# Graph network in two residual blocks on one core: set-up with edges loaded from two queues, weight products moved ahead and bias parts split in place

## The chip, the cores and the metric

The kernel runs on one core of a Trainium2 chip. The metric is the device time of one execution in microseconds (us), the median of several runs. A core has a matrix engine (PE, TensorE, whose weight loads the profile lists apart as PEld), a vector engine (DVE), a scalar engine (ACT), a general one (POOL, GpSimd) and a queue engine that only issues transfers (SP). SP, ACT and POOL can all issue DMA transfers; the profile writes their issue instructions as SPq, ACTq and POOLq. Engines wait for each other on semaphores, which this kernel places by hand.

## The reference

There are N = 50000 nodes with D = 128 features, and E = 12500 edges, sorted by target node, each of one of R = 8 types.

```
x = layernorm(x + L0(x))
x = layernorm(x + L1(x))

L0: h = x @ W_emb + b_emb
    norm[edge] = 1 / (number of edges of one type at the edge's target)
    for l in 0, 1:
        W[r] = sum_b w_coe[l][r, b] * bases[l][b]          # 4 bases
        agg  = segment_sum((h[src] @ W[etype]) * norm, dst)
        h    = relu(batchnorm_l(agg + h @ self_loop[l]))
L1: Wr[r] = sum_b comp[r, b] * basis[b]                     # 20 bases, 128 x 128 each
    y = sum_r mean over incoming edges of type r of x[src] @ Wr[r]  +  x @ root + bias1
    out = graph attention of y (4 heads, softmax over a node's incoming edges and itself)
```

Most nodes have no incoming edge. For those the result is a dense chain of small products; only nodes with edges need gathered rows.

## The kernel before

**Tiles.** The edges lie in T = 98 tiles of 128, the last with 84. They are worked in 25 groups of four tiles (the last has two). The dense chain for all nodes runs in sub-tiles of 3 x 128 nodes, k = -2 to NSUB + 4, each step called `dense(k)` on every engine. A list `ITEMS`, made by `schedule()`, fixes for all engines how many dense steps follow each group: in layer 0 three per group for the first twelve steps and then one, 13 between layers 0 and 1, and so on. It is fixed when the program is built; an engine that waits does not take a later dense step in the meantime.

**Set-up.** SP issues eight edge loads (lines 357 to 362): `dst`, `src`, `etype` and `dst` moved by one, each as a block of 97 rows of 512 bytes and a tail of 84 or 83 elements. They fill `ei` (part of `G`) and count up `edges_loaded`. Then SP issues three loads of `x` (192 KB each, line 372). ACT waits for all eight (line 881), issues the 16 weight loads of `LOAD_LIST` (line 883) and then `comp` and `basis` in four blocks (lines 886 and 887). DVE waits for all eight edge loads too (line 1073), makes flags, one-hot masks and indices (lines 1074 to 1099), counts edges per type (1103 to 1125), makes the coefficients of layer 0 (1137 to 1145), splits them into three bf16 parts (1151, 1154), and then folds batch norm into weights and biases (1158 to 1213). `dense_weights` reaches 7 at line 1213. PE combines the types' weights (line 641: eight products with an ACT copy of each, line 943), and after that makes the products of `W_emb` and `root` with the other weights (lines 644 to 650).

**Biases.** The bias rows of layer 0 (`BRV`) and of all layers (`BR`) are needed as bf16 parts on several partitions. DVE splits them on partition 0 (lines 1151 to 1198). SP carries the parts over to `B3` and, through `bv_d` in DRAM, to `BVH` (lines 411, 414 and 418). PE waits for that (`bias_ready`, at the end of its set-up), and SP does, before either goes into the loop.

**The loop of layer 0.** Step s runs from -1 to 25. PE transposes group s + 1 (source rows `g3` in `G`, line 710; target rows `xd3` in `XD`, line 723), makes the messages of group s (lines 734 to 750), its rows (762, 764) and the way back of group s - 1 (775), and then the dense steps. The coefficients come from DRAM (`cb_d`, line 426) into a ring of three buffers in `CBM`; the first two buffers lie on the set-up's weights, and so does the third.

**POOL's order.** POOL issues, in this order and each as an indirect transfer of 128 rows: first gathers of groups 0 to 11 (96, line 555), 98 scatters of slot numbers to `sm_d` (line 569), a wait for these, for `flags_stored` and for `relation_done`, the first gathers of groups 12 to 24 (100), look-ups of six groups (24, line 581), and then the gathers of layer 1 from `h_d` (line 555 again). It begins when DVE has set the indices (`indices_ready`, line 1097).

**Layer 1, layer 2, attention** follow, with the dense steps between them, and at the end 98 scatters of rows to `out` (line 611).

Of the kernel before, what the change touches and what calls it, by code (L numbers as in the profile page):

```python
# [6 lines left out]
def gnn_program(nc, x, src, dst, etype, W_emb, b_emb, bases, w_coe, self_loop, bn_gamma, bn_beta,  # L7
# [9 lines left out]
    P = 128  # L17
# [41 lines left out]
    with ctx:  # L59
# [3 lines left out]
        def sem(name):  # L63
            return ctx.enter_context(nc.semaphore(name))
# [11 lines left out]
        bv_d = dram("bv_d", (3 * B, D), bf16)  # L76
# [8 lines left out]
        def places(buf, rows, widths):  # L85
# [30 lines left out]
        BVH = sb("BVH", [8 * B, D], bf16)  # L116
        A8 = sb("A8", [P, 2 * H])
# [31 lines left out]
        PAIRS = [(i, j) for i in range(3) for j in range(3) if i + j < 4]  # L149
# [8 lines left out]
        (Wemb, rt, gbb, attb, wcb, slf, sc, vt, wT, wbc, BR, BRV, Cm, IM, tmp, FBC, fld, bs, bn4) = places(  # L158
            CBM, P, [D, D, D, 2 * D, 2 * R * B, 2 * D, 2 * D, 2 * D, 2 * D, 2 * P, BRW, B * D, P, D, D, 2 * T, 2 * T, 2 * B * D, 8 * D])
# [8 lines left out]
        rest_c, rest_b = OH[:, 0:B * P], F[0:1, BRW:BRW + B * D]  # L168
        BRH = [a.bitcast(bf16) for a in (OH[0:1, B * P:B * P + 256], OH[0:1, B * P + 256:B * P + 512], Q1[0:1, 3 * BRW // 2:3 * BRW // 2 + 256])]
        B3h = Q1[0:1, 0:3 * BRW // 2].bitcast(bf16)  # L170
        bsp = F[0:1, 0:BRW]
# [39 lines left out]
        parts_ready, bias_parts, bias_parts_stored = sem("parts_ready"), sem("bias_parts"), sem("bias_parts_stored")  # L211
        weight_products, act_weights, dve_weights = (sem(n) for n in ("weight_products", "act_weights", "dve_weights"))
        dense_weights, dense_products, bias_ready = (sem(n) for n in ("dense_weights", "dense_products", "bias_ready"))
# [141 lines left out]
        def _(sp):  # L355
            sp.wait_ge(edge_tiles_set, 1)
            for k, a in enumerate((dst, src, etype)):
                sp.dma_start(ei[0:T - 1, k * P:(k + 1) * P],
                             a[0:LE].rearrange("(t e) -> t e", e=P)).then_inc(edges_loaded, 16)
                sp.dma_start(ei[T - 1:T, k * P:k * P + TAIL], a[LE:E].unsqueeze(0)).then_inc(edges_loaded, 16)  # L360
# [26 lines left out]
            for q in range(XRING):  # L387
                load_x(q)

# [13 lines left out]
            sp.wait_ge(parts_taken, 9)  # L403
            sp.dma_start(wr_d, SR).then_inc(parts_stored, 16)
            sp.wait_ge(parts_stored, 16)
            for j in range(PART):
                sp.dma_start(cut(Wr[j * IP:(j + 1) * IP, :], D), wr_d[j * R:(j + 1) * R, :].rearrange("r (i o) -> i r o", o=D)
                             ).then_inc(parts_moved, 16)
            sp.wait_ge(dve_weights, 5)
            for k in range(3):  # L410
                sp.dma_start(B3[k:k + 1, :], B3h[:, k * BRW:(k + 1) * BRW]).then_inc(bias_ready, 16)
            sp.wait_ge(bias_parts, 3)
            for k in range(3):
                sp.dma_start(bv_d[k * B:(k + 1) * B, :].rearrange("b f -> (b f)").unsqueeze(0), BRH[k]).then_inc(bias_parts_stored, 16)
            sp.wait_ge(bias_parts_stored, 3 * 16)
            for i in range(3):
                n = 3 if i < 2 else 2
                sp.dma_start(BVH[3 * i * B:(3 * i + n) * B, :], bv_d[0:n * B, :]).then_inc(bias_ready, 16)
            sp.wait_ge(bias_ready, (3 + 3) * 16)
# [28 lines left out]
            def before(l, s):  # L448
# [71 lines left out]
        def _(g_):  # L520
# [9 lines left out]
            g_.affine_select(out=ident[:, :], in_=ident[:, :], compare_op=ALU.not_equal, fill=1.0, base=0,  # L530
                             pattern=[[-1, P]], channel_multiplier=1).then_inc(ident_ready, 1)
            g_.iota(iota_i[:, :], pattern=[[P, T]], base=0, channel_multiplier=1)
# [86 lines left out]
        def _(pe):  # L619
# [15 lines left out]
            pe.wait_ge(bases_loaded, 2 * PART * 16)  # L635
            nc.tensor.transpose(BK[4][0:PART * NB, 0:PART * R], CB, ident[0:PART * R, 0:PART * R]).then_inc(bases_combined, 1)
            pe.wait_ge(parts_taken, 1)
            for q in range(8):
                if q >= 4:
                    pe.wait_ge(parts_taken, q - 2)  # L640
                nc.tensor.matmul(BK[1 + q % 4][0:PART * R, :], CT, BT[:, q * 512:(q + 1) * 512], start=True, stop=True).then_inc(bases_combined, 1)
            pe.wait_ge(parts_taken, 9)
            pe.wait_ge(act_weights, 2)
# [3 lines left out]
            pe.wait_ge(dve_weights, 1)  # L647
            nc.tensor.matmul(BK[2][:, D:2 * D], wbc[:, 0:P], slf[:, 0:D], start=True, stop=True)
            nc.tensor.matmul(BK[3][:, :], wbc[:, 0:P], bs[:, 0:B * D], start=True, stop=True)
            nc.tensor.matmul(BK[2][:, 3 * D:4 * D], wbc[:, P:2 * P], gw[:, :], start=True, stop=True).then_inc(weight_products, 1)  # L650
            pe.wait_ge(dve_weights, 3)
# [7 lines left out]
            pe.wait_ge(bias_ready, (3 + 3) * 16)  # L659
# [66 lines left out]
            def messages(l, g):  # L726
# [153 lines left out]
        def _(act):  # L880
            act.wait_ge(edges_loaded, 8 * 16)
            for dst_ap, src_ap in LOAD_LIST:
                act.dma_start(dst_ap, src_ap).then_inc(weights_loaded, 16)
            act.wait_ge(blocks_zeroed, 1)
            for j in range(PART):
                act.dma_start(CB[j * R:(j + 1) * R, j * NB:(j + 1) * NB], comp).then_inc(bases_loaded, 16)
                act.dma_start(cut(BT[j * NB:(j + 1) * NB, :], D), basis[:, j * IP:(j + 1) * IP, :]).then_inc(bases_loaded, 16)
# [50 lines left out]
            nc.scalar.copy(wT[:, :], BK[0][:, 0:2 * D]).then_inc(act_weights, 1)  # L938
            act.wait_ge(bases_combined, 1)
            nc.scalar.copy(CT, BK[4][0:PART * NB, 0:PART * R]).then_inc(parts_taken, 1)  # L940
            for q in range(8):
                act.wait_ge(bases_combined, q + 2)
                nc.scalar.copy(SR[:, q * 512:(q + 1) * 512], BK[1 + q % 4][0:PART * R, :]).then_inc(parts_taken, 1)
            act.wait_ge(dve_weights, 1)
            nc.scalar.activation(vt[:, :], vt[:, :], ACT.Sqrt).then_inc(act_weights, 1)
# [119 lines left out]
        def _(v):  # L1065
# [53 lines left out]
            for r in range(1, R):  # L1119
                o = slice(r * P, (r + 1) * P)  # L1120
                link(nc.vector.scalar_tensor_tensor(out=wq, in0=CNT[:, o], scalar=0.0, in1=nrm, op0=ALU.is_equal, op1=ALU.mult))
                link(nc.vector.tensor_tensor(nrm, wq, CNT[:, o], ALU.max))
            link(nc.vector.tensor_reduce(inv, Q1.rearrange("p (r e) -> p e r", e=P), AX.X, ALU.add))
# [5 lines left out]
            v.wait_ge(weights_loaded, LOADS * 16)  # L1129
            nc.vector.tensor_copy(nrm_late, nrm)  # L1130
            nc.vector.tensor_copy(wcb1[:, :], wcb[0:T, R * B:2 * R * B])
# [26 lines left out]
            nc.vector.tensor_copy(wbc[:, 0:P], bemb[:, 0:1].broadcast_to([P, P]))  # L1158
            nc.vector.tensor_copy(wbc[:, P:2 * P], b1c[:, 0:1].broadcast_to([P, P]))
            nc.vector.tensor_scalar_add(vt, bnv, BN_EPS).then_inc(dve_weights, 1)  # L1160
# [9 lines left out]
            nc.vector.tensor_tensor(cut(BRV, D), cut(BK[3][:, :], D), bc_mid(sc[:, 0:D], B), ALU.mult)  # L1170
            nc.vector.tensor_tensor(M[0][:, :], BK[2][:, 0:D], sc[:, 0:D], ALU.mult)
            nc.vector.tensor_copy(M[2][:, :], BK[2][:, 2 * D:3 * D])
            nc.vector.tensor_tensor(BR[:, OFF_B0:OFF_B0 + D], BK[2][:, D:2 * D], sc[:, 0:D], ALU.mult)
            nc.vector.tensor_copy(BR[:, OFF_B1:OFF_B1 + D], vt[:, D:2 * D])
            nc.vector.tensor_tensor(attb[:, 0:D], attS[:, :], attb[:, D:2 * D], ALU.add)
# [5 lines left out]
            for a, m, to in ((ident[:, :], 0, A8[:, 0:H]), (ident[:, :], 1, A8[:, H:2 * H]), (gbb, 0, C8[:, 0:H]), (gbb, 0, C8[:, H:2 * H])):  # L1181
                link(nc.vector.tensor_tensor(tmp, a, attb[:, m * D:(m + 1) * D], ALU.mult))
                link(nc.vector.tensor_reduce(to, cut(tmp, HD), AX.X, ALU.add))

            nc.vector.tensor_scalar(Cm, ident[:, :], -1.0 / P, None, ALU.add).then_inc(dense_weights, 1)
            nc.vector.tensor_tensor(IM, M[2][:, :], ident[:, :], ALU.add).then_inc(dense_weights, 1)
# [5 lines left out]
            split(BRH, BRV[0:1, :], rest_b, bias_parts)  # L1192
            link(nc.vector.tensor_copy(B3h[:, 0:BRW], BR[0:1, :]))
            nc.vector.tensor_tensor(bsp, BR[0:1, :], B3h[:, 0:BRW], ALU.subtract).then_inc(dve_weights, 2)
            v.wait_ge(dve_weights, 3)
            link(nc.vector.tensor_copy(B3h[:, BRW:2 * BRW], bsp))
            link(nc.vector.tensor_tensor(bsp, bsp, B3h[:, BRW:2 * BRW], ALU.subtract))
            link(nc.vector.tensor_copy(B3h[:, 2 * BRW:3 * BRW], bsp))
            v.sem_inc(dve_weights, 2)
# [356 lines left out]
```

## Time and profile before

| | us |
|---|---|
| median of three runs | 1438.52 (1437.14 to 1441.67) |
| the profiled execution | 1437.54 |
| its span | 1435.8 |
| edges landed, DVE begins | 17.11 |
| POOL's first gather | 24.45 |
| PE's first transpose of the loop | 95.30 |
| POOL's last first gather issued | 449.84 |
| POOL's first gather of layer 1 | 483.06 |

All times in a row of a trace are us from the start of the span. A timeline row has: start, duration, engine, line, operation, tile written and tile read, shapes, how often (xN: that many in a row, the duration covers all), and in brackets the idle time ahead of it with what ended it; "issue" is time in which the engine waited for nothing that the profile shows.

### The profile page before, as it was taken

Reading aid. Unit: us, or ns where it says so; the run is one execution under the profiler, and the core shown is the slowest. Engines: PE = TensorE matmul, PEld = TensorE weight load, DVE = VectorE, ACT = ScalarE, POOL = GpSimd, SP = SyncE. Lnnn points to the kernel's source line nnn. Section 1 sums busy time; section 2 is a strip of 40 time slices with the busy share of each in tenths; the row PEclk is TensorE's granted clock in tenths of the full one; section 3 lists DMA queues with packets and bytes.
Section 4 is the critical chain, followed back from the end, with each engine's and each line's share of the span. In section 5 each row is a group of like instructions: output and inputs, shape, how many; then the busy total and the mean of one; then the engine's idle time right before and its main releaser. Section 6 shows DMA issues by size and latency. Waiting matters only on the chain. (4 is left out here: it accounts for less than half of the span.)

```text
span 1435.8 us, 20336 instructions
## 1 busy us (share of the span) xinstructions
PE 1175.0 (82%) x5814; PEld 777.8 (54%) x5814; DVE 985.7 (69%) x2623; ACT 722.7 (50%) x1977; POOL 876.9 (61%) x805
## 2 busy tenths in 40 slices
PE   0459959979999989999999889999999788339760
PEld 0036746646655766666665645555556566237650
DVE  5657726646655569989999777667665688679760
ACT  0216747756455877877778822222222578404330
POOL 5777777767777777778720077770000777506775
PEclk9969989989999999999999899999999799559995
DMA  5646758757877456667775322222211233103321
GB/s 124 121 147 201 182 113 183 181 168 217 260 243 214 151 155 199 211 207 219 221 226 187 108 74 60 59 61 62 52 50 44 76 101 113 60 22 89 100 66 34
DMA packets 192394, 192.47 MB, mean 134 GB/s; under 512 B 30652, under 2 KB 153445, under 8 KB 192044
## 3 DMA queue, kind: packets, MB, share of 16 engines
q1 hardware_dynamic: 163588, 167.00, 39.7%
q0 software_dynamic: 25184, 21.18, 5.9%
q10 hardware_dynamic: 3512, 2.99, 1.0%
q8 instruction: 49, 0.80, 0.2%
q14 instruction: 61, 0.50, 0.1%
HBM read 142.59 MB, written 66.19 MB: 145 GB/s over the span
## 5 line engine op out<-in xcount | busy, mean ns | idle before, releaser
L555 POOL DMA_INDIRECT G<-l_d,slot_i x98 | 102.6, 1046 | 175.1 <-issue 175.1
L555 POOL DMA_INDIRECT G<-y_d,slot_i x98 | 114.7, 1171 | 122.4 <-issue 122.4
L750 PE MATMUL BK<-CBM,V 128*128 128x512 f32 (+1 forms) x400 | 180.0, 593 | 0.0
L742 PE MATMUL BK<-CBM,V 128*128 128x512 f32 (+1 forms) x400 | 172.3, 584 | 0.0
L1261 DVE TENSOR_TENSOR CBM<-CBM,EW 128x2048 f32<-128x2048 f32 (+1 forms) x50 | 112.4, 2248 | 76.0 <-ACT EW L952 64.6
L1304 DVE TENSOR_TENSOR_SCAN EW<-FLG,EW,BK 128x512 f32<-128x512 uint8 x96 | 120.5, 1255 | 58.7 <-PE BK L750 32.8
L670 PEld LDWEIGHTS BK<-KC,pT 128*128 128x128 f32 x782 | 107.0, 199 | 77.1 <-issue 67.2
L611 POOL DMA_INDIRECT out<-CBM,lead_i x98 | 98.4, 1004 | 82.3 <-ACT CBM L1056 52.8
L670 PE MATMUL BK<-KC,pT 128*128 128x129 f32 x782 | 116.0, 286 | 33.1 <-DVE Z L1238 33.1
L1280 DVE SCALAR_TENSOR_TENSOR CBM<-TYP,EW 128x512 f32<-128x512 uint8 (+1 forms) x200 | 122.9, 678 | 27.7 <-PE BK L742 26.8
L555 POOL DMA_INDIRECT G<-in_x,src_i x98 | 111.1, 1133 | 34.3 <-issue 29.6
L555 POOL DMA_INDIRECT XD<-in_x,lead_i x98 | 113.6, 1159 | 29.9 <-issue 29.9
L555 POOL DMA_INDIRECT G<-h_d,slot_i x98 | 112.2, 1144 | 29.8 <-issue 29.8
L928 ACT ACTIVATE Z<-Z,small 128x128 f32<-128x128 f32 x391 | 127.2, 392 | 0.0
L742 PEld LDWEIGHTS BK<-CBM,V 128*128 128x128 f32 x400 | 76.2, 191 | 92.6 <-issue 75.9
L569 POOL DMA_INDIRECT sm_d<-G,lead_i x98 | 108.0, 1102 | 29.9 <-issue 29.9
L581 POOL DMA_INDIRECT slot_i<-sm_d,src_i x98 | 106.9, 1091 | 29.9 <-issue 29.9
L963 ACT ACTIVATE EW<-EW,b2c 128x512 f32<-128x512 f32 (+1 forms) x25 | 17.8, 713 | 207.5 <-DVE EW L1304 207.5
L1238 DVE SCALAR_TENSOR_TENSOR Z<-BK,small,bcB 128x128 f32<-128x128 f32 x391 | 113.2, 345 | 12.4 <-DMA out<-Z 7.7
L750 PEld LDWEIGHTS BK<-CBM,V 128*128 128x128 f32 x400 | 74.5, 191 | 87.0 <-issue 86.5
L693 PE MATMUL BK<-xT,M 128*128 128x384 f32 (+1 forms) x262 | 112.8, 514 | 0.2
L699 PE MATMUL BK<-hT,M 128*128 128x384 f32 (+1 forms) x262 | 110.4, 505 | 0.0
(313 smaller groups left out, 2558.2 us busy)
## 6 DMA issues: line engine op xcount, KB each, us to landing
CBM<-cb_d SPq DMA_DIRECT2D x48, 1024.0 KB, 7.3
XB<-in_x SPq DMA_DIRECT2D x130, 192.0 KB
out<-Z SPq DMA_DIRECT2D x130, 192.0 KB, 2.1
xs_d<-G SPq DMA_DIRECT2D x24, 256.0 KB, 7.0
hT_d<-EW SPq DMA_DIRECT2D x24, 256.0 KB
h_d<-EW SPq DMA_DIRECT2D x24, 256.0 KB
EW<-hT_d SPq DMA_DIRECT2D x24, 256.0 KB, 3.8
EW<-xs_d SPq DMA_DIRECT2D x24, 256.0 KB, 7.5
```

The source lines that it names most:

```text
L555: g_.indirect_dma_start(out=to[:, t, :], out_offset=None, in_=table, in_offset=bass.IndirectOffsetOnAxis(ap=idx[:, t:t + 1], axis=0), boun ...
L569: g_.indirect_dma_start(out=sm_d, out_offset=bass.IndirectOffsetOnAxis(ap=lead_i[:, t:t + 1], axis=0), in_=iota_i[:, t:t + 1], in_offset=None,
L670: nc.tensor.matmul(bank[:, t * (D + 1):(t + 1) * (D + 1)], pT[q % 3][:, t * D:(t + 1) * D], KC[:, :], start=True, stop=True)
L693: nc.tensor.matmul(BK[5][:, 0:n * D], M[0][:, :], xT[q % 3][:, 0:n * D], start=True, stop=True).then_inc(h1_made, 1)
L699: nc.tensor.matmul(BK[6][:, 0:n * D], M[1][:, :], hT[q % 2][:, 0:n * D], start=True, stop=True).then_inc(h2_made, 1)
L742: last = nc.tensor.matmul(u, V[2][:, r * D:(r + 1) * D], TYPED[q % 3][:, r % B * 512:r % B * 512 + c], start=False, stop=(r == R - 1))
L750: last = nc.tensor.matmul(u, V[l][:, b * D:(b + 1) * D], cb[:, b, :], start=False, stop=(b == B - 1))
L928: last = nc.scalar.activation(o, o, ACT.Copy, scale=rs2[q % 2][:, t:t + 1])
L1238: last = nc.vector.scalar_tensor_tensor(out=Z[y][:, t * D:(t + 1) * D], in0=norm_bank(q)[:, t * (D + 1):t * (D + 1) + D], scalar=rs1[q % 2 ...
L1261: nc.vector.tensor_tensor(cb, cb, bc_mid(XT[n % 2][:, 0:c], B), ALU.mult).then_inc(coefs_applied, 1)
L1280: nc.vector.scalar_tensor_tensor(out=TYPED[q % 3][:, r % B * 512:r % B * 512 + c], in0=TYP[g % 2][:, 0:c], scalar=float(r), in1=HM[:, 0:c] ...
L1304: nc.vector.tensor_tensor_scan(SUM[n % 2][:, 0:c], FLG[:, t0 * P:t0 * P + c], source, first, ALU.mult, ALU.add).then_inc(sums_ready, 1)
```

## The change

- The edge loads are dealt over two queues: SP issues `dst` and `dst` moved by one, ACT issues `src` and `etype` before it waits for all eight.
- SP issues `comp` and `basis` right after the first loads of `x`; ACT no longer does.
- DVE makes `wbc`, the new block matrix `WB`, `wcb1` and `vt` (`dve_weights` 1) ahead of line 1123 instead of behind the coefficients. ACT takes the square root of `vt` at once, and PE makes the weight products ahead of the types' weights. The latter use two banks (0 and 7) in place of four.
- The bias product of layer 0 is made with 32 columns of `WB` so that each base's row comes out eight times on partitions 0 to 31. DVE then splits it there into its parts with factors 0 or -1 from a small table `part_steps` that POOL makes (four affine_selects), writes `BVH` and `B3` itself, and `bv_d` and 9 transfers of SP are gone. The split stands behind `dense_weights` 7; so do the score columns `A8` and `C8` (8 operations). PE waits for `bias_parts` in the first group instead of ahead of the loop.
- SP stores `wr_d` in step 0 of the loop and reads it back in step 1. In step 0 it also waits for `score_columns`, since `gbb`, `attb` and `tmp` now lie in the third buffer of the ring.
- The schedule of dense steps and POOL's order of gathers, scatters and look-ups are as before.

```diff
-        PAIRS = [(i, j) for i in range(3) for j in range(3) if i + j < 4]
+        PAIRS = [(i, j) for j in range(3) for i in range(3) if i + j < 4]
...
-            for k, a in enumerate((dst, src, etype)):
-                sp.dma_start(ei[0:T - 1, k * P:(k + 1) * P],
-                             a[0:LE].rearrange("(t e) -> t e", e=P)).then_inc(edges_loaded, 16)
-                sp.dma_start(ei[T - 1:T, k * P:k * P + TAIL], a[LE:E].unsqueeze(0)).then_inc(edges_loaded, 16)
+            sp.dma_start(ei[0:T - 1, 0:P], dst[0:LE].rearrange("(t e) -> t e", e=P)).then_inc(edges_loaded, 16)
+            sp.dma_start(ei[T - 1:T, 0:TAIL], dst[LE:E].unsqueeze(0)).then_inc(edges_loaded, 16)
...
             for q in range(XRING):
                 load_x(q)
+            sp.wait_ge(blocks_zeroed, 1)
+            for j in range(PART):
+                sp.dma_start(CB[j * R:(j + 1) * R, j * NB:(j + 1) * NB], comp).then_inc(bases_loaded, 16)
+                sp.dma_start(cut(BT[j * NB:(j + 1) * NB, :], D), basis[:, j * IP:(j + 1) * IP, :]).then_inc(bases_loaded, 16)
...
-            sp.wait_ge(bias_ready, (3 + 3) * 16)
             sp.wait_ge(dense_weights, 7)
             sp.wait_ge(coefs_stored, (3 + 8) * 16)
...
+                    if s == 0:
+                        sp.wait_ge(parts_taken, 9)
+                        sp.dma_start(wr_d, SR).then_inc(parts_stored, 16)
+                        sp.wait_ge(score_columns, 1)
+                    if s == 1:
+                        sp.wait_ge(parts_stored, 16)
+                        for j in range(PART):
+                            sp.dma_start(cut(Wr[j * IP:(j + 1) * IP, :], D), wr_d[j * R:(j + 1) * R, :].rearrange("r (i o) -> i r o", o=D)
+                                         ).then_inc(parts_moved, 16)
...
+            g_.memset(part_steps[:, :], -1.0)
+            g_.memset(WB, 0.0)
...
+            for k, first in enumerate((3 * B, 6 * B, 1, 2)):
+                last = g_.affine_select(out=part_steps[:, k:k + 1], in_=part_steps[:, k:k + 1], compare_op=ALU.is_gt, fill=0.0,
+                                        base=1 - first, pattern=[[0, 1]], channel_multiplier=1)
...
-            pe.wait_ge(bias_ready, (3 + 3) * 16)
+            pe.wait_ge(parts_taken, 9)
             pe.wait_ge(dense_weights, 7)
...
                 if l == 0:
+                    if g == 0:
+                        pe.wait_ge(bias_parts, 2)
...
+            act.wait_ge(edge_tiles_set, 1)
+            for k, a in enumerate((src, etype)):
+                act.dma_start(ei[0:T - 1, (k + 1) * P:(k + 2) * P], a[0:LE].rearrange("(t e) -> t e", e=P)).then_inc(edges_loaded, 16)
+                act.dma_start(ei[T - 1:T, (k + 1) * P:(k + 1) * P + TAIL], a[LE:E].unsqueeze(0)).then_inc(edges_loaded, 16)
             act.wait_ge(edges_loaded, 8 * 16)
...
+            for full, rest, part, k, to in ((full_v, rest_v, part_v, 0, BVH), (full_b, full_b, part_b, 2, B3)):
+                for step, a in ((k, full), (k + 1, rest)):
+                    link(nc.vector.tensor_copy(part, a))
+                    link(nc.vector.scalar_tensor_tensor(out=rest, in0=part, scalar=part_steps[0:full.shape[0], step:step + 1],
+                                                        in1=a, op0=ALU.mult, op1=ALU.add))
+                nc.vector.tensor_copy(to[:, :], rest).then_inc(bias_parts, 1)
```

## Rows read from the trace of the kernel before

**Rows 1.** Waits of POOL, 24 to 483 us (line waited for: us, times, longest)
```profile
POOL G L555 <- DMA sm_d<-G,lead_i: 4.7, 1, 4.7
```

**Rows 2.** Timeline of POOL: first gather, last scatter, late gathers, look-ups, layer 1
```profile
24.45 1.19 POOL L555 DMA_INDIRECT G<-in_x,src_i  x1 [0.32 <-issue]
...
297.55 0.98 POOL L569 DMA_INDIRECT sm_d<-G,lead_i  x1 [0.30 <-issue]
303.26 1.04 POOL L555 DMA_INDIRECT G<-in_x,src_i  x1 [4.73 <-DMA sm_d<-G,lead_i]
...
442.55 1.00 POOL L555 DMA_INDIRECT XD<-in_x,lead_i  x1 [0.30 <-issue]
...
451.14 1.00 POOL L581 DMA_INDIRECT slot_i<-sm_d,src_i  x1 [0.30 <-issue]
...
483.06 1.00 POOL L555 DMA_INDIRECT G<-h_d,slot_i  x1 [0.30 <-issue]
```

**Rows 3.** Timeline of PE in layer 0: transposes of groups 0, 12, 13, 14, 23
```profile
95.30 1.12 PE L710 MATMUL BK<-ident,G 128*128 128x128 f32 x4 [5.23 <-DMA BVH<-bv_d]
...
309.83 1.12 PE L710 MATMUL BK<-ident,G 128*128 128x128 f32 x4 [4.16 <-DMA G<-in_x,src_i]
316.57 1.11 PE L723 MATMUL BK<-ident,XD 128*128 128x128 f32 x4 [5.63 <-DMA XD<-in_x,lead_i]
...
334.99 0.60 PE L710 MATMUL BK<-ident,G 128*128 128x128 f32 x4
...
345.43 0.60 PE L710 MATMUL BK<-ident,G 128*128 128x128 f32 x4
...
446.03 0.66 PE L723 MATMUL BK<-ident,XD 128*128 128x128 f32 x4 [1.66 <-DMA XD<-in_x,lead_i]
```

**Rows 4.** Timeline of SP's and POOL's issues in the first 10 us, and DVE's first operation
```profile
2.70 2.19 SPq L360 DMA_DIRECT2D G<-in_src  x1
...
7.63 1.92 SPq L362 DMA_DIRECT2D G<-in_dst  x1
...
9.14 0.59 POOL L538 DMA_DIRECT2D sm_d<-G  x1
9.59 1.33 SPq L372 DMA_DIRECT2D XB<-in_x  x3
...
17.11 0.43 DVE L1074 CAST G<-G 98x512 f32<-98x512 int32 x1 [17.11 <-DMA G<-in_dst]
```

**Rows 5.** Windows: us, PE, PEld, DVE, ACT, POOL busy, PE clock, DMA share, GB/s
```profile
3.00:9.00 6.00, 0.00 (x0) 0.00 (x0) 0.00 (x0) 0.00 (x0) 6.00 (x4) 1.00 0.07 21
...
12.50:17.00 4.50, 0.00 (x0) 0.00 (x0) 0.00 (x0) 0.00 (x0) 0.00 (x0) 1.00 0.59 36
```

**Rows 6.** Issues by line in the first 30 us: KB each, us to landing
```profile
sm_d<-G POOLq DMA_DIRECT2D x1, 0.3 KB, 8.2
```

**Rows 7.** Waits of SP, the whole span
```profile
SPq L394 <- DMA fl_d<-TYP: 2.0, 1, 2.0
```

**Rows 8.** Timeline of the set-up: DVE's weights, PE's products
```profile
54.84 13.86 PE L641 MATMUL BK<-XD,G 80*32 80x512 f32 x16 [0.27 <-ACT G L940]
...
59.30 0.43 DVE L1151 CAST EW<-EW 98x512 bf16<-98x512 f32 x1
...
71.08 1.75 DVE L1162 RECIPROCAL CBM<-CBM 128x256 f32<-128x256 f32 x1 [10.64 <-ACT CBM L945]
...
76.60 0.69 DVE L1169 TENSOR_TENSOR V<-BK,CBM 128x512 f32<-128x512 f32 x1 [1.59 <-PE BK L650]
...
79.05 0.36 DVE L1177 TENSOR_TENSOR CBM<-CBM 128x128 f32<-128x128 f32 x1
...
89.20 0.16 DVE L1201 COPY b1n<-BK 128x1 f32<-128x1 f32 x1
...
90.62 0.15 DVE L1213 TENSOR_TENSOR b0c<-b0e,BK 128x1 f32<-128x1 f32 x1
```

**Rows 9.** Timeline of DVE: its first operation in the loop
```profile
101.97 2.29 DVE L1261 TENSOR_TENSOR CBM<-CBM,EW 128x2048 f32<-128x2048 f32 x1 [11.20 <-DMA CBM<-cb_d]
```

More of the change, by code:

```diff
@@ L210, in gnn_program @@
         coefs_ready, coefs_stored, coefs1_ready, coefs1_stored = (sem(n) for n in ("coefs_ready", "coefs_stored", "coefs1_ready", "coefs1_stored"))
-        parts_ready, bias_parts, bias_parts_stored = sem("parts_ready"), sem("bias_parts"), sem("bias_parts_stored")
+        parts_ready, steps_set, bias_parts, score_columns = sem("parts_ready"), sem("steps_set"), sem("bias_parts"), sem("score_columns")
         weight_products, act_weights, dve_weights = (sem(n) for n in ("weight_products", "act_weights", "dve_weights"))
-        dense_weights, dense_products, bias_ready = (sem(n) for n in ("dense_weights", "dense_products", "bias_ready"))
+        dense_weights, dense_products = sem("dense_weights"), sem("dense_products")
         blocks_zeroed, bases_loaded, bases_combined, parts_taken, parts_stored, parts_moved, relation_done = (
@@ L634, in _ @@
             nc.tensor.transpose(BK[0][:, D:2 * D], rt[:, :], ident[:, :]).then_inc(weight_products, 1)
[L635 to L643, printed above, removed]
+            pe.wait_ge(act_weights, 1)
+            pe.wait_ge(dve_weights, 1)
             nc.tensor.matmul(BK[1][:, :], wT[:, 0:D], bs[:, 0:B * D], start=True, stop=True)
@@ L646, in _ @@
             nc.tensor.matmul(BK[2][:, 2 * D:3 * D], wT[:, D:2 * D], gw[:, :], start=True, stop=True)
-            pe.wait_ge(dve_weights, 1)
             nc.tensor.matmul(BK[2][:, D:2 * D], wbc[:, 0:P], slf[:, 0:D], start=True, stop=True)
-            nc.tensor.matmul(BK[3][:, :], wbc[:, 0:P], bs[:, 0:B * D], start=True, stop=True)
+            for b in range(B):
+                nc.tensor.matmul(BK[3][0:8 * B, 0:D], WB[:, b * 8 * B:(b + 1) * 8 * B], bs[:, b * D:(b + 1) * D],
+                                 start=(b == 0), stop=(b == B - 1))
             nc.tensor.matmul(BK[2][:, 3 * D:4 * D], wbc[:, P:2 * P], gw[:, :], start=True, stop=True).then_inc(weight_products, 1)
+            pe.wait_ge(bases_loaded, 2 * PART * 16)
+            nc.tensor.transpose(BK[4][0:PART * NB, 0:PART * R], CB, ident[0:PART * R, 0:PART * R]).then_inc(bases_combined, 1)
+            for q in range(8):
+                pe.wait_ge(parts_taken, max(q, 1))
+                nc.tensor.matmul(BK[(0, 7)[q % 2]][0:PART * R, :], CT, BT[:, q * 512:(q + 1) * 512], start=True, stop=True
+                                 ).then_inc(bases_combined, 1)
             pe.wait_ge(dve_weights, 3)
@@ L883, in _ @@
                 act.dma_start(dst_ap, src_ap).then_inc(weights_loaded, 16)
[L884 to L887, printed above, removed]
             def dense(k):
@@ L938, in _ @@
             nc.scalar.copy(wT[:, :], BK[0][:, 0:2 * D]).then_inc(act_weights, 1)
+            act.wait_ge(dve_weights, 1)
+            nc.scalar.activation(vt[:, :], vt[:, :], ACT.Sqrt).then_inc(act_weights, 1)
             act.wait_ge(bases_combined, 1)
@@ L1122, in _ @@
                 link(nc.vector.tensor_tensor(nrm, wq, CNT[:, o], ALU.max))
+            v.wait_ge(weights_loaded, LOADS * 16)
+            nc.vector.tensor_copy(wbc[:, 0:P], bemb[:, 0:1].broadcast_to([P, P]))
+            nc.vector.tensor_copy(wbc[:, P:2 * P], b1c[:, 0:1].broadcast_to([P, P]))
+            v.wait_ge(steps_set, 1)
+            for b in range(B):
+                nc.vector.tensor_copy(WB[:, b * 8 * B + b:(b + 1) * 8 * B:B], bemb[:, 0:1].broadcast_to([P, 8]))
+            nc.vector.tensor_copy(wcb1[:, :], wcb[0:T, R * B:2 * R * B])
+            nc.vector.tensor_scalar_add(vt, bnv, BN_EPS).then_inc(dve_weights, 1)
             link(nc.vector.tensor_reduce(inv, Q1.rearrange("p (r e) -> p e r", e=P), AX.X, ALU.add))
@@ L1156, in _ @@
             split(WSH, WS, rest_c, parts_ready)
-            nc.vector.tensor_copy(wbc[:, 0:P], bemb[:, 0:1].broadcast_to([P, P]))
-            nc.vector.tensor_copy(wbc[:, P:2 * P], b1c[:, 0:1].broadcast_to([P, P]))
-            nc.vector.tensor_scalar_add(vt, bnv, BN_EPS).then_inc(dve_weights, 1)
+            nc.vector.tensor_scalar(Cm, ident[:, :], -1.0 / P, None, ALU.add).then_inc(dense_weights, 1)
             v.wait_ge(act_weights, 2)
```

62 lines of the change are left out of this document (18 added, 44 removed).

## The prediction, made before the kernel was changed

> **What bounds the kernel now.** I began with the time line of the set-up, since all edits lie there, and asked who waits for its end. PE's first transpose of the loop stands at 95.30, released by the last transfer of bias parts [rows 3]; DVE had finished `dense_weights` 7 at 90.62 + 0.15 [rows 8]. So the end of the set-up does start the loop. The next question is whether an earlier loop ends earlier, and for that I read who feeds it. The waits of POOL from 24 to 483 us show, beside its own pause of 0.30 us ahead of each instruction [rows 2], a single wait: 4.7 us for its own scatters [rows 1]. Its time line tells the rest: 194 transfers from 24.45 to 298.53, the wait, 100 gathers from 303.26, 24 look-ups from 451.14, the first gather of layer 1 at 483.06 with no wait ahead of it [rows 2]. POOL is one unbroken chain from its first gather to layer 1, and nothing in the loop holds it.
>
> Then PE against that chain. Groups 0 to 11 are gathered early; group 12 is the first behind the scatters. PE came for it, waited 4.16 us at 309.83 for the source rows, and again 5.63 us at 316.57 for the target rows [rows 3]. From 334.99 to 345.43 it takes 10.44 us for a group with one dense step. POOL needs (451.14 - 303.26) / 100 x 8 = 11.8 us for a group of eight gathers [rows 2]. POOL is the slower, so PE meets it again: it waits 1.66 us for the target rows of group 23 at 446.03 [rows 3], whose last gather was issued at 442.55 [rows 2]. So the second half of layer 0 hangs on POOL, and all that follows PE's last meeting with it (the rest of layer 0, 13 dense steps, layers 1 and 2) hangs on that point. The start of the loop at 95.30 is not in this chain. The start of POOL at 24.45 is: it follows the edges' landing at 17.11 [rows 4] by 7.34 us of DVE, PE and POOL work on the indices, which the change leaves alone.
>
> **The change part by part.**
>
> *End of the set-up.* Call E the time at which the edges have landed, 17.11 now [rows 4]. DVE's coefficients and their split end at 59.30 + 0.43, E + 42.6 [rows 8]. About 1.5 us of small operations (`wbc`, `WB`, `wcb1`, `vt`; ten operations of some 0.15 us by the steps of their like, an estimate) now lie ahead: E + 44.1. The wait of 10.64 us for ACT's square root goes [rows 8], since `vt` is ready 17 us earlier. From the reciprocal at 71.08 to the next wait's start (76.60 - 1.59 = 75.01) DVE needs 3.9, and Cm 0.2: E + 48.3. From 76.60 to the end of L1177 (79.05 + 0.36) it needs 2.8; the 512-column bias product becomes one of 128 on 32 partitions, so I take 2.5: E + 50.8 [rows 8]. Then PE transposes the biases and DVE goes on; L1201 stands at 89.20, and the operation that released PE had ended at about 87.5: 1.7, and from 89.20 to 90.77 another 1.6 [rows 8]. The set-up ends at E + 54.1 instead of 95.30 - 17.11 = E + 78.2. That is **24 us** sooner. The bias transfers (95.30 - 90.77 = 4.5 us [rows 3, 8]) are gone, and the split and the score operations now stand behind this path.
>
> *Is anything late in their place?* PE: the weight products took at most 76.60 - 71.08 = 5.5 us, then come the types' weights with 13.86 [rows 8]; begun at about E + 27 they end at E + 47, four us ahead of the bias transposes. Eight bank copies of ACT share 13.86 us, so 1.7 each, and two banks are enough while a copy is shorter than that (DVE's copy of as many columns took 0.43 [rows 8]). SP: the coefficient stores end issuing at about E + 46; the flag store took 2.0 us to land [rows 7], POOL's small one 8.2 [rows 6], so E + 48 to E + 54. Their cover is E + 54; without it the loop starts later, which costs nothing, as shown below. DVE behind `dense_weights` 7: the split and the score operations, 19 of 0.3 to 0.43 us (an estimate from L1177 and L1151 [rows 8]), together 5.7 to 8.2; the first coefficients land 6.7 us after the loop's start (101.97 against 95.30) [rows 3, 9], so at most 1.5 us show. PE's wait for `bias_parts` lies behind DVE's split and ahead of the coefficients, hidden by the same landing. SP's wait for `score_columns` holds queued behind it the bias row, the coefficients of group 2 and the loads of x, for up to 3 us; three x tiles are already loaded. The wr_d store and read-back are needed by step 5.
>
> *What the 24 us are worth.* PE reaches its wait for group 12 at about 305.7 - 24 = 282 and stands there until the same gather lands. The first half of layer 0 moves into an idle stretch of PE that grows from 4.2 to some 28 us. No dense step can fill it: their places are fixed. The restart after the idle time costs as before: PE transposes four tiles in 1.12 us both at 95.30, after 5 us and more of idleness, and at 309.83 after 4.16, against 0.60 later [rows 3]. So the 24 us are worth **0**. Were the cover gone (PE's wait at 309.83 absent) each us of set-up would be worth one us.
>
> *The edge loads.* This is the part on POOL's chain. Between 3 and 9 us DMA moves 21 GB/s at a share of 0.07, one sixteenth of the engines [rows 5]; at the same time three of SP's four tail loads stand about 2 us in issue (2.19 and 1.92 the first and last of them [rows 4]). Two or more edge blocks were queued at each of these moments, and the rate did not rise: the blocks of 97 rows go through one DMA engine one after the other. Four blocks of 49.7 KB at 21 to 22 GB/s are 9.0 to 9.4 us, from 2.9 to 12. Yet DVE starts at 17.11 [rows 4]; between 12.5 and 17 DMA moves only 36 GB/s while its share is 0.59 [rows 5], with the x loads issued at 9.59 [rows 4] in flight, and POOL's small store issued at 9.14 [rows 4] takes 8.2 us to land as well [rows 6].
> With two queues, either the same DMA engine serves both. Then the data are in at 12 as now, and what can be gained is the tail of 5 us, at best down to a landing time of 2.0 [rows 7]: E between 14.0 and 17.1. Or each queue has an engine of its own; the data are in at 7.4 and E lies at 9.5 to 12. Against both: the x loads are issued some 2 to 5 us sooner and `basis` (four of 320 KB) right behind them, ahead of ACT's `etype`; this could cost up to 5 us.
> The rule for this: "DMA: Bandwidth & Descriptors" in the Trainium skill, sections on why a DMA increments its semaphore by 16 and on issuing engines, says that a transfer from SP or ACT is split over the largest number up to 16 that divides its outer size, always on the lowest-numbered engines, and that issuing from several queues saves only issue time. By that rule 97 rows give one engine, which the share of 0.07 agrees with, and the same one for both queues; no run here has shown the second half. By it the sum is that of the first case.
> I take the first case, since the rows show no second engine at work, and its middle: E = 15.5, **1.6 us** sooner.
>
> *POOL's own additions* (two memsets and four affine_selects, all of them small) lie ahead of its store at 9.14 [rows 4], and its next work begins behind 23 (24.45 less its mask steps): they would need over 13 us to be late, so nothing. Its transfers are lengthened now and then by other work (274.1 us for 194 where 0.98 + 0.30 each would be 248 [rows 2]); that follows the groups, whose number by the end of the chain is the same: 0, within 1 us either way.
>
> **Sum.** 1437.54 (the profiled execution; span 1435.8 and 1.7 around it) - 1.6 = **1436.0**. The median of the runs is 1.0 above the profiled one, inside their scatter.
>
> **The rivals.**
> 1. *Two queues, two DMA engines.* The edge blocks stream at 42 GB/s, E lands at 9.5 to 12, POOL starts 5 to 7.7 us sooner: 1431, in the middle. For it: nothing in the trace shows which engine ACT's queue uses. Against it: with several blocks queued the rate stayed at one sixteenth.
> 2. *Slower: early x and basis loads crowd the edges.* The place is the second edge block of ACT's queue, between 7 and 20 us. Three x loads of 192 KB and `basis`, 1.9 MB in all, are now queued from about 6 us beside it, and the trace already has a slow stretch of 36 GB/s when the x loads run. If that stretch must end first and now includes `basis`, E is 19 to 22, and POOL starts 2 to 5 us late: 1441. It decides for slower by the bound below once E passes 21.4.
> 3. *The set-up counts in full.* If PE, not POOL, sets the second half, 24 + 1.6 us come out: 1412. For it: between the waits PE works without a pause, 10.44 us a group [rows 3], only 1.4 us less than POOL. Against it: the two waits for group 12 and that for group 23.
> 4. *The change does nothing on POOL's chain:* E stays at 17.1, 1437.5. This lies within my case.
>
> **How the numbers follow.** My case (E from 14.0 to 18, including rival 4) 0.74: 1434.4 to 1438.5. Rival 1 0.12, rival 2 0.10, rival 3 0.03, other 0.01. The range takes in the middle of rival 1, 1431, and rival 2's middle, 1441. Within 0.3% means within 4.3 us, about what a measurement of this kernel can tell from no change. Faster than that: most of rival 1, rival 3 and a little for scatter, 0.18. Slower: the upper half of rival 2 and scatter, 0.07. The rest, 0.75, is no change.
>
> **What would show it.** DVE's first operation at 14 to 17 (right), at 9.5 to 12 (rival 1), beyond 19 (rival 2); POOL's first gather 7.3 us behind it. PE's first L710 at about 70. PE's wait at group 12 of 25 to 30 us, with that transpose at 308 in place of 309.83. POOL's first gather of layer 1 as much sooner as its first gather was. The prediction is wrong if POOL's chain is held anywhere by the loop, if PE no longer waits at group 12, or if POOL's transfers change in length.

## The result and the profile after

The changed kernel takes **1432.16 us** (median of seven runs, 1428.81 to 1435.13) against 1438.52 for the one before, 6.4 us less; the ratio is 0.9949 with a 95% interval of 0.9932 to 0.9966. It is faster by 0.5%. The forecast was 1436.0, with a range of 1431 to 1441 and 0.75 for no change that can be measured: the time lies in the range, near its lower end, and outside the band of the case I held likeliest (1434.4 to 1438.5). The profiled execution took 1435.13, the slowest of the seven; places in the trace are sharper than its total.

Edges and POOL's start, timeline of the changed kernel (compare [rows 2, 4]):

```profile
1.43 0.35 SPq L357 DMA_DIRECT2D G<-in_dst  x1
1.44 0.51 ACTq L886 DMA_DIRECT2D G<-in_src  x1
...
3.03 4.38 SPq L360 DMA_DIRECT2D G<-in_dst  x1
...
7.45 1.31 SPq L370 DMA_DIRECT2D XB<-in_x  x3
...
9.84 0.58 POOL L539 DMA_DIRECT2D sm_d<-G  x1
...
13.63 0.43 DVE L1077 CAST G<-G 98x512 f32<-98x512 int32 x1 [13.63 <-DMA G<-in_dst]
...
20.97 1.18 POOL L556 DMA_INDIRECT G<-in_x,src_i  x1 [0.33 <-issue]
```

The edges land 3.48 us sooner (13.63 for 17.11), POOL starts 3.48 sooner (20.97 for 24.45). SP's last tail load now stands 4.38 us in issue. Windows of the changed kernel (columns as in [rows 5]) say why:

```profile
5.00:8.00 3.00, 0.00 (x0) 0.00 (x0) 0.00 (x0) 0.00 (x0) 3.00 (x1) 1.00 0.07 22
12.50:17.00 4.50, 0.99 (x4) 0.92 (x5) 3.30 (x20) 0.00 (x0) 0.00 (x0) 1.00 0.72 194
```

With blocks queued from two engines DMA still moves 22 GB/s at a share of 0.07, about one of 16 engines: one DMA engine serves both queues. Between 12.5 and 17 us it now moves 194 GB/s, where it moved 36 [rows 5].

The end of the set-up and DVE's first operation in the loop, timeline of DVE (compare [rows 8, 9]):

```profile
67.14 0.15 DVE L1205 TENSOR_TENSOR b0c<-b0e,BK 128x1 f32<-128x1 f32 x1
...
74.38 2.29 DVE L1270 TENSOR_TENSOR CBM<-CBM,EW 128x2048 f32<-128x2048 f32 x1 [0.61 <-DVE C L1221]
```

The types' products, the first transpose of the loop and those of group 12, timeline of PE (compare [rows 3, 8]):

```profile
45.02 7.05 PE L650 MATMUL BK<-XD,G 80*32 80x512 f32 x16 [0.27 <-ACT G L945]
...
67.39 1.09 PE L711 MATMUL BK<-ident,G 128*128 128x128 f32 x4 [0.93 <-issue]
...
303.90 1.11 PE L711 MATMUL BK<-ident,G 128*128 128x128 f32 x4 [26.54 <-DMA G<-in_x,src_i]
310.48 1.11 PE L724 MATMUL BK<-ident,XD 128*128 128x128 f32 x4 [5.47 <-DMA XD<-in_x,lead_i]
```

`dense_weights` 7 comes at 67.29, 53.7 us behind the edges (54.1 forecast). PE's loop starts at 67.39 instead of 95.30, and then PE stands 26.54 us at group 12, where it stood 4.16. PE comes for group 12 28.3 us sooner (277.36 for 305.67); 22.4 of them are in that wait, and the other 5.9 are the gather that now lands sooner.

POOL's way to layer 1, timeline (compare [rows 2]):

```profile
294.87 0.98 POOL L570 DMA_INDIRECT sm_d<-G,lead_i  x1 [0.30 <-issue]
297.29 1.04 POOL L556 DMA_INDIRECT G<-in_x,src_i  x1 [1.44 <-DMA sm_d<-G,lead_i]
```

Its wait for the scatters is 1.44 instead of 4.73 us. What the DMA engines do during that wait, windows of the kernel before and of the changed one:

```profile
298.50:303.30 4.80, 4.80 (x32) 3.74 (x30) 3.56 (x14) 4.46 (x14) 0.07 (x2) 1.00 0.89 254
...
295.85:297.30 1.45, 0.00 (x0) 0.00 (x0) 0.00 (x0) 0.00 (x0) 0.01 (x2) 0.50 0.02 0
```

Before, the loop works on and keeps the DMA engines at a share of 0.89; now PE, DVE and ACT stand still and the share is 0.02. The first gather of layer 1 stands at 477.79 instead of 483.06: 5.3 us sooner. The start gives 3.5 and the wait 3.3, and 1.5 are given back in transfers that took longer. So two things moved POOL's chain, and I had put only one into the sum, at half its size. The runs below ask where each comes from.

### The profile page after: what moved, and what is told of

Same layout as the page of the kernel before. It is cut to its first block and busy times, and to the rows that moved or that the text cites. A ratio compares the mean times of both kernels' runs of the same rounds, so it can differ in the third digit from the quotient of the medians.

```text
span 1433.4 us, 20348 instructions
## 1 busy us (share of the span) xinstructions
PE 1173.0 (82%) x5820; PEld 779.3 (54%) x5820; DVE 983.4 (69%) x2628; ACT 723.3 (50%) x1977; POOL 879.2 (61%) x811
## 5 line engine op out<-in xcount | busy, mean ns | idle before, releaser
L582 POOL DMA_INDIRECT slot_i<-sm_d,src_i x98 | 114.7, 1170 | 29.9 <-issue 29.9
L556 POOL DMA_INDIRECT G<-h_d,slot_i x98 | 104.7, 1069 | 29.8 <-issue 29.8
```

The costliest lines, as they stand in the source:

```text
L556: g_.indirect_dma_start(out=to[:, t, :], out_offset=None, in_=table, in_offset=bass.IndirectOffsetOnAxis(ap=idx[:, t:t + 1], axis=0), boun ...
L582: g_.indirect_dma_start(out=slot_i[:, t:t + 1], out_offset=None, in_=sm_d, in_offset=bass.IndirectOffsetOnAxis(ap=src_i[:, t:t + 1], axis= ...
```

## The experiments

Times are medians. Ratios are to the kernel before as it was measured together with each run, with the 95% interval; they come from the runs of both kernels and differ a little from the quotients of the medians. The median of the kernel before was 1439.16 beside e1, e2, e4 and e5, 1437.34 beside e3, e8, e9 and e10, and 1438.51 beside e6, e7, e11 and e12, so differences of times from different groups are uncertain by a microsecond or two, and the ratios are the better measure. Landing (DVE's first operation), loop start (PE's first transpose) and the rest come from the one profiled execution of each; that of e1 took 1429.55, 8 us below its median, so its places are the least typical. "Store" is the time at which POOL issues its small store to `sm_d`.

| kernel | store | landing | loop start | wait for group 12 | wait for scatters | layer 1 | time, ratio |
|---|---|---|---|---|---|---|---|
| before | 9.14 | 17.11 | 95.30 | 4.16 | 4.73 | 483.06 | 1438.52 |
| changed | 9.84 | 13.63 | 67.39 | 26.54 | 1.44 | 477.79 | 1432.16, 0.9949 |
| e1: before, two queues | 9.14 | 15.98 | 90.05 | none | 3.02 | 476.06 | 1437.71, 0.9994 (0.9979 to 1.0008) |
| e2: changed, one queue | 9.84 | 12.86 | 74.39 | 16.66 | 2.40 | 474.87 | 1432.39, 0.9948 (0.9934 to 0.9962) |
| e3: before, x held | 9.13 | 16.18 | 88.28 | 8.55 | 5.00 | 482.42 | 1436.33, 0.9999 (0.9985 to 1.0012) |
| e8: before, basis on SP | 9.13 | 16.61 | 84.95 | 9.81 | 2.63 | 477.27 | 1436.65, 0.9987 (0.9971 to 1.0004) |
| e9: changed, basis on ACT | 9.84 | 12.93 | 66.55 | 29.78 | 1.43 | 474.29 | 1431.04, 0.9956 (0.9940 to 0.9972) |
| e10: changed, loop later | 9.84 | 13.50 | 87.60 | 11.38 | 3.19 | 478.97 | 1436.33, 0.9986 (0.9971 to 1.0001) |
| e11: before, stores held | 14.23 | 12.90 | 88.25 | none | 2.05 | 475.33 | 1434.03, 0.9961 (0.9948 to 0.9974) |
| e12: changed, stores early | 9.31 | 16.43 | 70.20 | 17.81 | 1.43 | 478.89 | 1432.36, 0.9952 (0.9935 to 0.9969) |
| e4: changed, 96 rows | 9.84 | 5.19 | 62.83 | 27.76 | 1.43 | 470.77 | 1427.62, 0.9918 (0.9899 to 0.9937) |
| e5: changed, other dealing | 9.85 | 13.77 | 67.34 | none | 2.64 | 479.77 | 1419.43, 0.9862 (0.9845 to 0.9880) |
| e6: e4 with a dealing | 9.84 | 5.14 | 62.85 | none | 3.61 | 472.43 | 1414.14, 0.9824 (0.9808 to 0.9841) |
| e7: before, dealing of e5 | 9.13 | 17.35 | 89.87 | none | 1.94 | 493.54 | 1436.37, 0.9987 (0.9968 to 1.0005) |

**e1 and e2: the second queue, alone and taken away.**

```diff
 # e1 (from before): SP keeps the dst loads; ACT, ahead of its wait for the edges:
+            act.wait_ge(edge_tiles_set, 1)
+            for k, a in enumerate((src, etype)):
+                ...
 # e2 (from changed): the same edit undone, eight loads on SP
```

> The kernel before, with one edit: ACT issues the src and etype loads ahead of its wait for the edges, SP the two dst loads. Theory (POOL's unbroken chain decides): edges landed near 13.6 as in the changed kernel (17.11 before), POOL's first gather near 21.0, its wait for the scatters stays near 4.7 us since the loop runs beside it as before, POOL's first gather of layer 1 at 483.1 - 3.5 = 479.6, total 3 to 4 us below before. Rival (the set-up's end is what counts): the loop's start moves by the same 3.5, so this kernel alone would not tell; it is the pair with e2 that does. Rival on the edges (it was the earlier x and basis loads that helped, not the second queue): landing stays at 17.

> The changed kernel with all eight edge loads back on SP in the order of before. Theory: edges land at 17.1, loop start near 71 (24 us sooner than before), POOL's first gather at 24.4, PE waits 25 us and more for group 12, wait for the scatters 1.4 in place of 4.7 because the DMA engines are quiet beside it, first gather of layer 1 at 479.5 to 481.5, total 1 to 3 us below before. Rival (the set-up counts in full or in part): total 10 to 24 us below before.

The theory, that the second queue moves the landing and the landing the time, missed in both. The second queue alone brings the landing to 15.98, not 13.6, and no gain in time beyond the interval; without it the changed kernel lands its edges at 12.86, sooner than with it, and keeps its whole gain. So the second queue is not the cause, and something else of the set-up moved the landing. Of the rivals, the set-up counting for 10 us and more falls too: e2 is some 6 to 7 us below the kernel before.

**e3, e8, e9: the x loads and the basis loads.**

```diff
 # e3 (from before)
+            sp.wait_ge(edges_loaded, 8 * 16)
             for q in range(XRING):
                 load_x(q)
 # e8 (from before): comp and basis move from ACT to SP behind load_x
 # e9 (from changed): they move back to ACT behind LOAD_LIST
```

> The kernel before; SP waits for all edges ahead of its first three x loads. Nothing else. Question: what sets the landing at 17.11, when the data of the last edge block should be in at 12? Theory A (the x loads right behind the edge loads hold the last landing up): edges land at 13 to 14.5, POOL's first gather at 20.5 to 22, total 3 us below before. Theory B (it is POOL's stores to sm_d, or chance): landing stays at 15 to 17, total within 1.5 us of before.

> The kernel before with one edit: comp and basis are issued by SP right behind the x loads instead of by ACT behind the weights. Theory C (more work behind the x loads on SP's queue is what brought the landing from 17.1 to 13.6, 12.9 and 13.8 in the three kernels that have it): landing at 12.8 to 14, POOL's first gather near 20.7, total 3 to 4 us below before. If the landing was chance or the x loads' own doing: 15 to 17 and total within 1.5 us of before. The loop's start moves little either way (it ends the bias transfers), so the wait for the scatters should stay at 3 to 5 us.

> The changed kernel with comp and basis back on ACT behind the weights. Theory C: edges land at 16 to 17, POOL's first gather near 24, total 3 us above the changed kernel. Other theories (second queue, chance): landing 13 to 14, same total as the changed kernel. PE's types' weights come later by some 10 us; the loop start may move to 75, which stays hidden.

Neither theory A nor C holds: with no x load in flight the landing is 16.18, with basis on SP it is 16.61, and with basis back on ACT it is 12.93. My rival 2, that early x and basis loads crowd the edges, has little support. Holding or delaying them brings the landing 0.9 us (e3) and 0.7 us (e9) sooner, far from the 2 to 5 us of that rival, and issuing the basis early in e8 costs nothing (16.61 for 17.11).

The table then sorts itself by another column. Where POOL issues its small store at 9.13 or 9.14, the edges land at 15.98 to 17.35 (five kernels); at 9.84, at 12.86 to 13.77 (five with blocks of 97 rows). The change moves this store by 0.70 us, because POOL makes `part_steps` and clears `WB` ahead of it, the item that I had costed at nothing.

**e11 and e12: the stores, moved alone, in both directions.**

```diff
 # e11 (from before)
+            g_.wait_ge(edges_loaded, 8 * 16)
             g_.dma_start(sm_d[0:NT * P, :].rearrange("(p j) o -> p (j o)", p=P), big_i[:, 0:NT]).then_inc(table_filled, 16)
 # e12 (from changed): the loop of four affine_selects moves behind both stores to sm_d
```

> The kernel before; POOL waits for all edges ahead of its two stores to sm_d (issued at 8.39 and 9.14 before, needed only at 150). Nothing else. Theory S (the edges' completion is held up by POOL's small store, whose 80 writes of 4 bytes are queued ahead of the last edge block's completion: the edges landed within 0.2 us of it in three of four kernels that issue it at 9.14, and at 12.9 to 13.8 in five that issue it at 9.84): edges land at 12.5 to 13.8, POOL's first gather at 20 to 21, total about 3.5 us below before. Rival (something else of the moved set-up): landing stays at 16 to 17.

> The changed kernel with POOL's four affine_selects for part_steps moved behind its two stores, which are then issued some 0.6 us sooner, near 8.5 and 9.25. Theory S: edges land at 16 to 17 again, POOL's first gather near 24, total 2 to 3 us above the changed kernel. Rival: landing stays at 12.9 to 13.8, total unchanged.

DVE's first operation in e11, from its timeline:

```profile
12.90 0.43 DVE L1075 CAST G<-G 98x512 f32<-98x512 int32 x1 [12.90 <-DMA G<-in_dst]
```

POOL's small store and DVE's first operation in e12:

```profile
9.31 0.59 POOL L535 DMA_DIRECT2D sm_d<-G  x1
...
16.43 0.43 DVE L1077 CAST G<-G 98x512 f32<-98x512 int32 x1 [16.43 <-DMA G<-in_dst]
```

Both landings are as theory S has them. Holding two stores that nobody needs before 150 us gives the kernel before 4.5 us by itself, and issuing them 0.53 us sooner sends the landing of the changed kernel back from 13.63 to 16.43. So when the stores are issued decides the landing. Which of the two does it is not shown: both runs move the store of 195 KB, 0.75 us ahead of the small one, by the same amount. "DMA: Bandwidth & Descriptors" in the Trainium skill, section on queues, rings and completion order, says that the write that counts up a semaphore lands only after every earlier write of the same DMA engine, across its queues; by that rule the loads' completion waits for the stores' writes on its engine if these come first, and the change of the landings agrees. It was not shown on which engine they meet, and the edges do not land together with the small store everywhere: they do so within some 0.2 us in four kernels (before, e3, e7, e8), but they land 1.2 us ahead of it in e1 and 3.4 us ahead in e12. The time of e12, however, did not follow its landing: it equals that of the changed kernel, where 2 to 3 us more were expected.

**e10: the loop 20 us later, nothing else.**

```diff
+            for _ in range(11):
+                link(nc.vector.tensor_reduce(Z[0][0:T, 0:P], Q1.rearrange("p (r e) -> p e r", e=P), AX.X, ALU.add))
             v.wait_ge(weight_products, 3)
```

> The changed kernel with 11 reductions of 1.87 us on DVE ahead of line 1193, whose result nobody uses: the set-up ends 20.6 us later, edges and POOL's start stay. Theory (the set-up's end is hidden by PE's wait for group 12): loop start near 88, the wait for group 12 near 6 instead of 26.5; of the 6.4 us that the change brought, only what came from the quieter DMA engines goes: POOL's wait for its scatters back at 3 to 5 us from 1.4, total 0 to 3 us above the changed kernel. Rival (loop start counts): 20 us above.

POOL's wait for its scatters in e10, from its timeline:

```profile
299.09 1.04 POOL L556 DMA_INDIRECT G<-in_x,src_i  x1 [3.19 <-DMA sm_d<-G,lead_i]
```

Twenty microseconds of set-up cost 4.2 by the medians and 5.3 by the ratios, not 20: the cover is real. But they cost more than the 0 to 3 that I expected. The wait for the scatters grows from 1.44 to 3.19, as expected. In the windows of that wait the DMA share is 0.02 in the four kernels in which it takes 1.43 or 1.44 (changed, e4, e9, e12). In e2 PE stands idle at group 12 as well, for 16.66 us, but transfers still run, at a share of 0.17, and the wait is 2.40. In the other nine the share is 0.47 to 0.96 and the wait 1.9 to 5.0. That the traffic lengthens the wait is read from these windows; no run changes it alone. The other 2.4 us are not seen in this one profile.

**e5 and e7: the cover taken away.**

```diff
-        DENSE = {0: lambda s: 3 if s < 12 else 1, "relations": 0, "between": (0, 13, 2), ...
+        DENSE = {0: lambda s: 4 if s < 8 else 3 if s < 12 else 1, "relations": 0, "between": (0, 4, 2), ...
```

> The changed kernel with the dense steps dealt otherwise: four per group instead of three for s below 8, and 4 between layers 0 and 1 instead of 13. Nothing else. Theory (24 us of set-up lie unused as PE's idle time ahead of group 12): nine dense steps of 2.9 us fit into that idle time, it shrinks from 26.5 to nearly 0, and the stretch between layer 0 and 1, where PE worked nine steps of 3.4 us more, shortens: total 15 to 28 us below the changed kernel. Rival (the steps between the layers hide the look-ups and the first gathers of layer 1, so taking them away bares a wait on POOL): 0 to 10 us below.

> The kernel before with only the other dealing of dense steps (four per group for s below 8, 4 between layers 0 and 1). Here the cover of the set-up is gone: PE comes 22 us late to group 12 and never waits for it. Theory: the set-up's 24 us now count in part, until PE has caught up with POOL at 1.3 us a group: this kernel is 8 to 15 us slower than the changed kernel with the same dealing (1419), so 1427 to 1434. Rival (the set-up's end is worth nothing in any dealing): 1419 to 1423.

e5 gains 12.7 us over the changed kernel, a little less than the 15 expected at least. PE no longer waits at group 12. Behind it, PE's longest wait up to layer 1 is for the first rows of layer 1:

```profile
PE BK L711 <- DMA G<-h_d,slot_i: 4.9, 1, 4.9
```

In the kernel before, the same dealing brings nothing (1436.37), and here POOL's chain breaks. Its timeline in e7:

```profile
493.54 0.99 POOL L555 DMA_INDIRECT G<-h_d,slot_i  x1 [14.27 <-issue]
```

POOL stands 14.27 us ahead of layer 1, and PE has no wait on a gather of groups 12 to 24. By its code POOL waits here for PE to be done with the rows of layer 0 and for the table `h_d` to be stored, and SP issues the last of these stores 2.7 us ahead of it, in the timeline of SP in e7:

```profile
490.85 0.37 SPq L490 DMA_DIRECT2D h_d<-EW  x1
```

So PE and the table of layer 0 are late. Between e7 and e5 lie 16.9 us (18.0 by the ratios), more than the 8 to 15 that I expected. The loop starts 22.5 us sooner in e5 and the edges land 3.6 sooner: without the cover the earlier set-up counts with most of its gain.

**e4 and e6: a version that beats both.**

```diff
-            sp.dma_start(ei[0:T - 1, 0:P], dst[0:LE].rearrange("(t e) -> t e", e=P)).then_inc(edges_loaded, 16)
...
+        def load_edges(eng, o, a, first):
+            n = (T - 2) * P
+            eng.dma_start(ei[0:T - 2, o:o + P], a[first:first + n].rearrange("(t e) -> t e", e=P)).then_inc(edges_loaded, 16)
+            eng.dma_start(ei[T - 2:T - 1, o:o + P], a[first + n:first + n + P].unsqueeze(0)).then_inc(edges_loaded, 16)
...
 # e6: e4, with DENSE 0: 4 if s < 7 else 3 if s < 12 else 1, "between": (0, 5, 2)
```

> The changed kernel, each edge array loaded as a block of 96 rows, one row and the tail, in place of 97 rows and the tail (12 loads, 6 from each queue). If the 97 rows go through one DMA engine because 97 has no divisor up to 16, and 96 rows are spread over 16, the 22 GB/s stretch goes, edges land at 6 to 9, POOL's first gather at 13 to 16, everything on its chain 5 to 7 us sooner than in the changed kernel, total 5 to 7 us below it. Rival (the landing is set by latency, store traffic or the x loads): landing stays above 12, total within 1.5 us of the changed kernel.

> The changed kernel with both: edge blocks of 96 rows as in the run with 12 edge loads, and dense steps dealt four per group for s below 7 and 5 between layers 0 and 1 (one less moved than in the earlier dealing, where PE waited 4.9 us for the first rows of layer 1). Theory: both gains add, since one moves POOL's chain and the other fills PE's idle time ahead of group 12: 12.5 and 5 us below the changed kernel, total 1413 to 1417. Rival: the chain sooner leaves PE late at group 12, and only one of the two counts: 1419 to 1425.

In blocks of 96 rows the edges are in at 5.19. A window of e4 (columns as in [rows 5]):

```profile
2.00:5.00 3.00, 0.00 (x0) 0.00 (x0) 0.00 (x0) 0.00 (x0) 2.76 (x10) 1.00 0.35 86
```

And DVE's first operation, from its timeline:

```profile
5.19 4.23 DVE L1080 CAST G<-G 98x512 f32<-98x512 int32 x1 [5.19 <-DMA G<-in_edge_type]
```

86 GB/s on the mean of three microseconds instead of 22, at a share of 0.35 instead of 0.07: the slow stretch was the one DMA engine. But that cast takes 4.23 us instead of 0.43 [rows 4], and POOL's first gather stands at 16.33: of 8.4 us at the landing 4.6 arrive, and 4.5 in the time. e6 joins both edits, with one dense step fewer moved: **1414.14 us**, 0.9824 of the kernel before, 24.4 us less. It is 18.0 us below the changed kernel, where e4 is 4.5 below and e5 12.7. The gains add, as the theory had it.

## Why the prediction came out as it did

*What bounds the kernel* held. POOL's chain and PE's wait at group 12 are where the earlier loop is absorbed; e10 (20 us later cost 4.2) and the pair e5, e7 (16.9 us once the cover is gone) show it from both sides.

*The end of the set-up*: the working came to 54.1 us behind the edges, 53.7 were measured; the wait for group 12 was forecast at 25 to 30 and is 26.54. One term inside was mis-sized without harm: the types' products, taken at 13.86 us, needed 7.05 and ended 38.4 us behind the edges instead of 47. Of DVE's work behind the set-up at most 1.5 us were to show; DVE's first operation in the loop stands 6.99 us behind the loop's start instead of 6.67, so 0.3 do. The restart after the idle time costs as before, as forecast: from the transposes of group 12 to those of group 13 are 25.16 us before and 25.05 now.

*"So the 24 us are worth 0"* failed. The prediction named as a sign against it that POOL's chain is held anywhere by the loop, and e10 shows it: with the later loop alone POOL's wait for its scatters grows from 1.44 to 3.19 us, and the time by 4.2. I looked for the loop's effect only through what it hands to POOL, and not for what its DMA traffic does beside POOL's single wait, for the scatters, which went from 4.73 us at a DMA share of 0.89 to 1.44 at 0.02. Sorted by loop start and landing, the ratios are 0.9987 to 0.9999 with both late (e1, e3, e8), 0.9961 and 0.9986 with only the landing early (e11, e10), 0.9952 with only the loop early (e12), 0.9948 to 0.9956 with both. So the loop's earlier start is worth between 1.5 (e11 to both early) and 6 us (both late to e12), and by most pairs the larger part of the gain. The wait for the scatters accounts for 1.8 of them on the mean: 3.4 us in the six kernels with the old dealing and a late loop, 1.6 in the five with an early one (e4 among them). The rest stays open: POOL's 194 transfers up to there took between 269.6 and 275.1 us from one kernel to another, in no order that follows the loop, so a single profile can't show it.

*The edge loads*: the term was 1.6 us and measured 3.5, and its cause was not among those I weighed. That both queues use one DMA engine was right, and so rival 1 (an engine for each, 1431) falls, though its time lay nearest to the result. But I read the 5 us between the data's arrival and the landing as a tail that a changed mix of traffic might shorten by an unknown part, with the x loads as the main suspect. The runs show the time at which POOL's two stores are issued in its place (e11, e12).

*"POOL's own additions ... so nothing"* failed in an instructive way: I asked what queues behind them on POOL, and not who waits for the store that they delay. Through that store they moved the landing: the four affine_selects alone account for 2.8 of the 3.5 us (e12).

*What the landing is worth.* I counted it in full. With a late loop, 4.2 us of landing gave 4.5 (e11), but e10 with 3.6 gave only 2.2; with an early loop, e12 and the changed kernel differ by 0.2 in time at 2.8 in landing. The two causes do not add in the measured times, and why is not settled; each interval reaches some 2 us to either side.

*The chances*: 0.75 for no change rested on the two terms above; with the measured 3.5 and 3.3 the same sum would have given 1430.8 and a forecast of faster. That the time lies in the range is in part luck: the sum had 1.6 us where 6.4 were measured, it started from the profiled execution, 1.0 below the median, and the lower end of the range, 1431, was there for rival 1, whose mechanism did not occur.

## What to carry to other kernels

Before a set-up is shortened, follow who waits for its end and for how long: here most of the 24 us went into a wait, and a new dealing of the work, which alone was worth nothing (e7), took 12.7 us of them out (e5). Costing an added instruction by the engine it runs on is half the work: ask also which transfers it delays, and what their place among other transfers decides. Look at a load's row count: in blocks of 96 rows the edges landed 8.4 us sooner than in blocks of 97.

## What the runs showed of the hardware

- The completion of loads moved by 3 to 4 us with the issue time of two unrelated stores of another queue, one of 195 KB and one of 80 x 4 bytes: 15.98 to 17.35 with the small one at 9.13 to 9.31, 12.86 to 13.77 at 9.84 or later, with nothing between (e4 and e6, whose loads land before the stores, aside).
- Loads of 97 rows moved 21 to 22 GB/s at a DMA share of 0.07 from one queue and from two; in blocks of 96 rows, 86 GB/s at 0.35. "DMA: Bandwidth & Descriptors" in the Trainium skill, section on why a DMA increments its semaphore by 16, has the number of engines as the largest divisor up to 16 of the outer size, and the lowest-numbered engines for both queues; the share of 0.07 with both queues at work agrees with that, and so does its rise in blocks of 96 rows.
- A DVE cast of 0.43 us took 4.23 while POOL was clearing a large tile (in e4 POOL's memset ran from 3.67 to 8.88, the cast from 5.19 to 9.42). That the memset is the cause was not tried.
- The 16 types' products took 7.05 us right behind other products, into two banks, where they had taken 13.86 behind an idle time of 14.32 us and one transpose, into four banks [rows 8]. The granted clock reads 1.00 in both stretches; what makes the difference stays open.
